# Eight chunks a ring block instead of six, and the 84 left-over buckets among the last blocks

**Profiler page.** How to read it: one execution, slowest core, us unless ns; L and a number is a source line. 1 busy time by engine, 2 the same in 40 slices (tenths; PEclk the granted TensorE clock), 3 DMA queues, 4 the chain that set the end, 5 groups by cost and what they waited for, 6 DMA issues and landing times.

```text
span 75.0 us, 911 instructions
## 1 busy us (share of the span) xinstructions
PE 50.4 (67%) x312; PEld 16.4 (22%) x312; DVE 44.3 (59%) x47; ACT 1.9 (3%) x3; POOL 35.9 (48%) x38
## 2 busy tenths in 40 slices
PE   0076959486683929295775939293957789999930
PEld 0011203030211213030302112130302132228920
DVE  4462709285664929193755739191937588999150
ACT  6000000000000000000000000000000000003000
POOL 6102409376573919294765839192846663300000
PEclk9999999999999999999999999999999999999999
DMA  0999999999999999999999999999999999999402
GB/s 17 391 418 435 442 413 435 450 405 435 442 413 442 435 405 450 405 442 442 405 435 420 420 450 413 428 442 405 442 423 412 426 413 401 399 390 391 134 0 70
DMA packets 3941, 28.95 MB, mean 386 GB/s; under 512 B 444, under 2 KB 868, under 8 KB 2020
## 3 DMA queue, kind: packets, MB, share of 16 engines
q1 hardware_dynamic: 3796, 28.87, 92.3%
q10 hardware_dynamic: 144, 0.07, 0.3%
HBM read 28.80 MB, written 0.13 MB: 386 GB/s over the span
## 4 chain that ended last, share of the span: by engine, by line
DMA 73%; PE 15%; SPq 5%; issue 2%; DVE 1%; DVEq 0%
DMA ring<-packed_dram 45%; DMA shrinking<-packed_dram 28%; PE products L153 10%; PE by_row L161 5%; SPq L129 2%; SPq L137 2%; SPq L127 1%; SPq L133 1%; DVE result L258 0%; DVE scale L253 0%; DVE positive L245 0%; DVE inverse L247 0%; SPq L130 0%; DVEq L252 0%; DVEq L244 0%
## 5 line engine op out<-in xcount | busy, mean ns | idle before, releaser
L153 PE MATMUL products<-ring 128*64 128x512 f32 x144 | 33.5, 601 | 15.7 <-DMA ring<-packed_dram 15.7
L208 DVE TENSOR_TENSOR lane_acc<-ring,lane_acc 128x1024 f32<-128x1024 f32 x24 | 29.5, 1229 | 20.9 <-DMA ring<-packed_dram 20.4
L282 POOL TENSOR_TENSOR pool_acc<-ring,pool_acc 128x512 f32<-128x512 f32 x24 | 30.6, 1277 | 20.5 <-DMA ring<-packed_dram 19.6
L153 PEld LDWEIGHTS products<-ring 128*64 128x64 f32 x144 | 9.3, 136 | 40.5 <-DMA ring<-packed_dram 26.8
L153 PE MATMUL products<-head 128*64 128x512 f32 x12 | 5.4, 1029 | 4.9 <-DMA head<-packed_dram 4.9
L208 DVE TENSOR_TENSOR lane_acc<-shrinking,lane_acc 128x1024 f32<-128x1024 f32 (+1 forms) x7 | 7.5, 1076 | 1.5 <-DMA shrinking<-packed_dram 1.3
L153 PE MATMUL products<-shrinking 128*64 128x512 f32 x28 | 7.5, 603 | 0.7 <-DMA shrinking<-packed_dram 0.7
L208 DVE TENSOR_TENSOR lane_acc<-head,lane_acc 128x1024 f32<-128x1024 f32 (+1 forms) x3 | 3.2, 1051 | 3.0 <-DMA head<-packed_dram 3.0
L282 POOL TENSOR_TENSOR pool_acc<-shrinking,pool_acc 128x512 f32<-128x512 f32 x2 | 2.6, 1282 | 2.4 <-DMA shrinking<-packed_dram 2.4
L282 POOL TENSOR_TENSOR pool_acc<-head,pool_acc 128x512 f32<-128x512 f32 x1 | 1.3, 1273 | 4.8 <-DMA head<-packed_dram 4.8
L153 PEld LDWEIGHTS products<-shrinking 128*64 128x64 f32 x28 | 2.0, 135 | 6.3 <-DMA shrinking<-packed_dram 4.3
(11 more groups left out here) (19 smaller groups left out, 6.3 us busy)
## 6 DMA issues: line engine op xcount, KB each, us to landing
ring<-packed_dram SPq DMA_DIRECT2D x12, 1728.0 KB, 13.5
shrinking<-packed_dram SPq DMA_DIRECT2D x1, 1440.0 KB, 16.5
tail<-packed_dram SPq DMA_DIRECT2D x5, 288.0 KB, 21.3
head<-packed_dram SPq DMA_DIRECT2D x1, 1152.0 KB, 5.6
shrinking<-packed_dram SPq DMA_DIRECT2D x1, 1152.0 KB, 18.9
shrinking<-packed_dram SPq DMA_DIRECT2D x2, 576.0 KB, 20.3
head<-packed_dram SPq DMA_DIRECT2D x1, 576.0 KB, 3.4
shrinking<-packed_dram SPq DMA_DIRECT2D x1, 288.0 KB, 21.1
```

The costliest lines, as they stand in the source:

```text
L153: return nc.tensor.matmul(products[DIM * tile:DIM * (tile + 1), :], chunk[:, 0:DIM], chunk[:, DIM:], start=False, stop=False, skip_group_c ...
L208: nc.vector.tensor_tensor(lane_acc[:, 0:lanes, :], chunks, lane_acc[:, 0:lanes, :], ALU.add).then_inc(vector_added, 1)
L282: nc.gpsimd.tensor_tensor(pool_acc[:, :], chunk, pool_acc[:, :], ALU.add).then_inc(pool_added, 1)
```

**Old kernel.**

- median of 3 runs: 77.41 us (77.27 to 77.51)
- profiled execution, its own time: 77.33 us
- span in the trace of that execution: 75.0 us
- busy: TensorE matmul, VectorE, GpSimd: 50.4 us, 44.3 us, 35.9 us
- moved by DMA: 28.95 MB, mean 386 GB/s over the span

**Computes.**

```python
# r_inputs: 512 x 12500, f32, uniform in 0..1; embeddings: 12500 x 64, f32
out = jnp.matmul(inputs, embeddings)
s = jnp.sum(inputs, axis=-1, keepdims=True)
out = jnp.where(s > 0, out / s, jnp.zeros_like(out))
```

**Change tried.** The ring has three slots of eight chunks, gone through three times: the same 72 chunks in nine blocks. The shrinking blocks are 6, 4, 2 and 1. The 84 left-over buckets are loaded ahead of the block of 2 and multiplied like the chunks there, embeddings held, into column half 0; GpSimd adds them to the sums. The tail by row has six single chunks, of which the last is loaded in two halves. VectorE takes 6 of a ring block's 8 chunks, 4 of 6 and 2 of 4, GpSimd the others. The sums' multiplies come after four tail chunks instead of three, and four semaphore counts of the setup are gathered into one, which TensorE awaits at its start.

```diff
-CHUNKS = 6
-SLOTS = 4
+CHUNKS = 8
+SLOTS = 3
 ROUNDS = 3
-SHRINKING = [5, 4, 2, 2, 1]
+SHRINKING = [6, 4, 2, 1]
-TAIL = 5
+TAIL = 6
+REST_AHEAD_OF = 2
-VECTOR_CHUNKS = {6: 4, 5: 4, 4: 3, 2: 2, 1: 1}
+VECTOR_CHUNKS = {8: 6, 6: 4, 4: 2, 2: 2, 1: 1}
+PREPARATIONS = 4
...
# loads
             for i, n in enumerate(SHRINKING):
+                if i == REST_AHEAD_OF:
+                    sp.dma_start(rest[0:REST, :], packed[TAIL_END:BUCKETS, :]).then_inc(rest_loaded, 16)
...
-            for c in range(TAIL):
+            for c in range(TAIL - 1):
                 at = SHRINKING_END + c * P
                 sp.dma_start(tail[:, c, 1:], packed[at:at + P, :]).then_inc(tail_loaded[c], 16)
+            at = TAIL_END - P
             cut = DIM + TILE_ROWS
-            sp.dma_start(rest[0:REST, 1:1 + cut], packed[TAIL_END:BUCKETS, 0:cut]).then_inc(rest_loaded[0], 16)
-            sp.dma_start(rest[0:REST, 1 + cut:], packed[TAIL_END:BUCKETS, cut:]).then_inc(rest_loaded[1], 16)
+            sp.dma_start(tail[:, TAIL - 1, 1:1 + cut], packed[at:at + P, 0:cut]).then_inc(last_loaded[0], 16)
+            sp.dma_start(tail[:, TAIL - 1, 1 + cut:], packed[at:at + P, cut:]).then_inc(last_loaded[1], 16)
...
# TensorE
-            pe.wait_ge(products_cleared, 1)
+            pe.wait_ge(prepared, PREPARATIONS)
...
             for i, n in enumerate(SHRINKING):
+                if i == REST_AHEAD_OF:
+                    pe.wait_ge(rest_loaded, 16)
+                    multiply(rest[0:REST, :], 0)
                 pe.wait_ge(shrinking_loaded[i], 16)
                 for c in range(n):
                     mm = multiply(block_chunk(i, c), (FIRST_SHRUNK[i] + c) % TILES)
             mm.then_inc(products_done, 1)
...
-            add_tail(1, 3)
+            add_tail(1, 4)
             pe.wait_ge(lanes_summed, 2)
             for half in range(TILES):
                 add_by_row(half, lane_sum, tail[:, 0, 0:1])
-            add_tail(3, TAIL)
+            add_tail(4, TAIL - 1)
             for half in range(TILES):
-                pe.wait_ge(rest_loaded[half], 16)
-                add_by_row(half, rest[0:REST, 1 + DIM:], rest[0:REST, 0:1 + DIM]).then_inc(half_done, 1)
+                pe.wait_ge(last_loaded[half], 16)
+                add_by_row(half, tail[:, TAIL - 1, 1 + DIM:],
+                           tail[:, TAIL - 1, 0:1 + DIM]).then_inc(half_done, 1)
...
# GpSimd
             for i, n in enumerate(SHRINKING):
+                if i == REST_AHEAD_OF:
+                    adds += 1
+                    pool.wait_ge(rest_loaded, 16)
+                    nc.gpsimd.tensor_tensor(pool_acc[0:REST, :], rest[0:REST, DIM:], pool_acc[0:REST, :],
+                                            ALU.add).then_inc(pool_added, 1)
+                    pool.wait_ge(pool_added, adds)
```

More of the change, by code:

```diff
@@ L51 @@
 RING_POOL = CHUNKS - VECTOR_CHUNKS[CHUNKS]
-POOL_ADDS = OPENING_POOL + ROUNDS * SLOTS * RING_POOL + sum(n - VECTOR_CHUNKS[n] for n in SHRINKING)
+POOL_ADDS = OPENING_POOL + ROUNDS * SLOTS * RING_POOL + sum(n - VECTOR_CHUNKS[n] for n in SHRINKING) + 1
 def weighted_mean_kernel(nc, packed, out):
@@ L74, in weighted_mean_kernel @@
         tail = sb("tail", [P, TAIL, 1 + WIDTH])
-        rest = sb("rest", [P, 1 + WIDTH])
+        rest = sb("rest", [P, WIDTH])
         identity = sb("identity", [P, DIM])
@@ L92, in weighted_mean_kernel @@
         shrinking_loaded = [sem(f"shrinking_loaded{i}") for i in range(len(SHRINKING))]
-        tail_loaded = [sem(f"tail_loaded{c}") for c in range(TAIL)]
-        rest_loaded = [sem(f"rest_loaded{half}") for half in range(TILES)]
+        rest_loaded = sem("rest_loaded")
+        tail_loaded = [sem(f"tail_loaded{c}") for c in range(TAIL - 1)]
+        last_loaded = [sem(f"last_loaded{half}") for half in range(TILES)]
         slot_used = [sem(f"slot_used{s}") for s in range(SLOTS)]
-        products_cleared = sem("products_cleared")
-        by_row_cleared = sem("by_row_cleared")
+        prepared = sem("prepared")
         sums_cleared = sem("sums_cleared")
@@ L103, in weighted_mean_kernel @@
         identity_step = sem("identity_step")
-        ones_set = sem("ones_set")
         scale_cleared = sem("scale_cleared")
@@ L187, in _ @@
             mm.then_inc(products_done, 1)
-            pe.wait_ge(by_row_cleared, 1)
-            pe.wait_ge(ones_set, 2)
             add_tail(0, 1)
-            pe.wait_ge(identity_step, 1 + TILES)
             for half in range(TILES):
@@ L210, in add @@
                 dve.wait_ge(vector_added, adds)
-            nc.vector.memset(products[:, :], 0.0).then_inc(products_cleared, 1)
+            nc.vector.memset(products[:, :], 0.0).then_inc(prepared, 1)
+            nc.vector.memset(by_row[:, :, 0:TILE_GROUPS * (DIM + 1)], 0.0).then_inc(prepared, 1)
             nc.vector.memset(lane_acc[:, :, :], 0.0).then_inc(sums_cleared, 1)
-            nc.vector.memset(by_row[:, :, 0:TILE_GROUPS * (DIM + 1)], 0.0).then_inc(by_row_cleared, 1)
             dve.wait_ge(sums_cleared, 1)
@@ L286, in _ @@
             nc.gpsimd.memset(identity[:, :], 0.0).then_inc(identity_step, 1)
-            nc.gpsimd.memset(tail[:, :, 0:1], 1.0).then_inc(ones_set, 1)
-            nc.gpsimd.memset(rest[:, 0:1], 1.0).then_inc(ones_set, 1)
+            nc.gpsimd.memset(tail[:, :, 0:1], 1.0).then_inc(prepared, 1)
             nc.gpsimd.memset(scale[:, :], 0.0).then_inc(scale_cleared, 1)
@@ L293, in _ @@
                                         base=-DIM * t, pattern=[[-1, DIM]],
-                                        channel_multiplier=1).then_inc(identity_step, 1)
+                                        channel_multiplier=1).then_inc(identity_step if t + 1 < TILES else prepared, 1)
             pool.wait_ge(pool_cleared, 1)
```

**Effect.** New time over old: 1.0061, so slower.

The changed kernel takes 78.02 us (median of 20 runs, 77.54 to 78.61), the kernel before 77.51 us beside it (77.27 to 78.47): ratio 1.0061, 95% interval 1.0042 to 1.0080. So it is slower, by 0.5 us; the middle half of its times spreads over 0.4 us, that of the kernel before over 0.2. The traced span grew by more than the time, from 75.1 us (the usual span of the kernel before beside the experiments) to 76.1 us (median of the 20 runs).

A forecast was written before the change was run, and what follows sets the result against it. The prediction took loads to bound the middle (433 GB/s) and TensorE the end. Earlier landing, -0.3 and -0.25 us, plus later products, +0.9, summed to +0.35 us: 77.7 us, range 77.0 to 78.15.

The forecast's parts named there:

- first step: At the kernel's end, TensorE alone holds the chain of waits, 1.84, 0.56 and 3.29 us; left-over rows are read without a wait.
- second step: Behind the four-chunk block, two chunks run alone in their column half; products end 2.0 us after the last landing: +0.9 us.
- strongest way to a faster end: Behind the four-chunk block, the 84 buckets' matmul overlaps its neighbours; 0.9 us shrinks to 0.2, giving 77.05 us (faster: 0.26).
- third step: Before the products end, the last shrinking chunk lands earlier: 0.3 us from fewer ring blocks, 0.25 us from 44 fewer buckets.

**Why the prediction was right in the number and half right in the reason.**

**The main cause of the 0.5 us is an instruction fetch that collides with the last loads.** Near the end a block of 16 KB of instructions is fetched over one of the 16 DMA engines that bring the data, and takes 1.1 us of it. Before the change it started at 70.48 us, when the loads were nearly all sent. In the changed kernel it started at 69.74 us; one engine brought its part of the fifth single chunk late, and TensorE stood still for 0.71 us until 71.99. In each of the six traces with a fetch among the loads, one part of sixteen (or fourteen) of the last loads landed 1.0 to 1.7 us behind the others; in the three with the fetch behind them none was late by more than 0.3 us. The proof goes both ways. The kernel before with nothing altered but 39 idle instructions ahead, which fetched one block at 64.16 us, among the loads, and another at 73.75, behind all of TensorE's work, took 78.86 instead of 77.56 us, with a wait of 1.42 us. The changed kernel with a shorter TensorE program (it multiplies the first two chunks of a block again and again and leaves the products of the others out), which moved the fetch to 70.70 us, took 77.50 us (ratio 0.9990 to the kernel before) and waited for nothing. The Trainium skill ("Runtime: NRT & Kernel Launch", Instruction fetch mechanics) says that instructions are refilled in blocks of 16 KiB by a DMA queue of the engine's own, at a cost that is "mostly hidden". The trace agrees on the block (one packet, 0.02 MB); hidden it was only where the loads were nearly all sent.

**The prediction's first step, that TensorE sets the end, failed.** The prediction took over from the kernel before that the last rows are read without a wait, and let the end follow the products. In the changed kernel a load set the end. With the column halves swapped alone the products ended 0.5 us earlier, and the time stayed at 77.99 us, since the wait grew to 1.07 us.

**Its second step, that chunks alone in their column half end the products late, held.** It gave TensorE 4.7 us from the landing of the block of four to the end of the products; TensorE took 4.5 (63.77 to 68.28), without a pause. With the halves swapped the same stretch took 4.0 us. So the two lone chunks cost 0.5 us there; the prediction had put the gain of pairing them at 0.7. In the time this shows once the fetch is out of the way: swapping the halves then took it from 77.50 to 76.80 us, 0.7 us (0.5 us when each is set against the kernel before beside it). So the strongest way to a faster end, put at 77.05 us on the condition that the left-over buckets' matmul overlaps its neighbours, was a real one; the kernel as changed was not on it.

**The third step, that the last chunk for the products lands 0.55 us earlier (0.3 us for fewer rows and 0.25 us for less data), failed.** It landed at 66.66 us, in the kernel before at 66.61. The saving on rows is not clear of the scatter: the last ring block landed at 56.52 to 56.84 us in the six traces with eight chunks a block, at 56.74 and 56.82 in those of the kernel before, without and with the 39 idle instructions. What was saved on data was lost where the 84 left-over buckets come: from 63 to 64 us the changed kernel moved 251 GB/s and the kernel before 415. With the 84 buckets last again that stretch ran at 396 GB/s.

**Why the number came out all the same: by luck.** The forecast of 77.7 us let the products end 0.35 us later, from a landing 0.55 us earlier and 0.9 us more work behind it. They ended 0.54 us later, from a landing 0.05 us later and 0.5 us more behind it (1.62 instead of 1.13 us), so two misses nearly cancelled. The wait of 0.71 us, which the forecast did not have, came on top, and the time outside the traced span was some 0.4 us shorter. The two costs don't add up either, since each hides behind the other: with the fetch among the loads swapping the halves gained nothing (77.99 us), and with the halves swapped moving the fetch gained 1.2 us (77.99 to 76.80). Without both costs the change is worth about -0.7 us in time (76.80 against 77.47), but only -0.2 us in the traced span (74.9 against 75.1). These are differences between runs of which some multiplied the same chunks again and again, so they hold for the time, to some 0.2 us.

**What stays open:** what places the start of a fetch. With 39 more instructions there were two, at 64.16 and 73.75 us, where one at about 69.8 had been expected, and which of them is the former one at 70.48 us is not known; about 70 fewer instructions moved it by 1.0 us. When a fetch was asked for is not in the trace. Also, the time exceeds the traced span by 2.3 us in the kernel before and by 1.8 to 1.95 us in the changed kernel and all its variants, the one with the ring of before and the one with the left-over buckets last among them; these 0.4 us were not explained.

**What to carry to other kernels.**

When the chain ends on a load whose engines have nearly all gone idle (a DMA share near one sixteenth), look in the queues for an instruction packet just ahead. Here the length of TensorE's program alone decided which loads the fetch hit, and an edit of the order of work had moved it unseen. Move the fetch (shorten or pad the program) before judging the edit itself. And where matmuls share the array by column halves, keep neighbours in opposite halves across block borders and odd blocks too; one chunk in the same half as the next, and so two without a partner, cost 0.5 to 0.7 us here.

**What the runs showed that was not expected.**

- The DMA engine that is held up did not catch up: with the fetch at 64.16 us its part of every later load of whole chunks landed 1.3 to 1.8 us behind the other fifteen. TensorE's wait of 1.42 us for the first of them ended at 67.32, and the kernel took 1.3 us longer.
- The load of 84 buckets among loads of 128 slowed the stretch around it to 251 GB/s, with the DMA share at 1.07, so the engines were busy, not idle; in the five other runs with this order the same microsecond had 300 to 336 GB/s. Here are the windows from 62 to 65 us of the changed kernel, and the middle one of the kernel before. The Trainium skill ("DMA: Bandwidth & Descriptors", Why a DMA increments its semaphore by 16 and not by 1) says that a load uses the largest number of engines up to 16 that divides its slowest dimension, which is 14 for 84. The trace agrees: 14 parts of this load landed between 63.99 and 64.60 us, against 16 of a whole chunk. Whether that is the reason for the slow stretch was not tried.

```profile
62.00:63.00 1.00, 1.00 (x8) 0.29 (x4) 1.00 (x1) 0.00 (x0) 0.92 (x2) 1.00 0.91 362
63.00:64.00 1.00, 0.74 (x6) 0.20 (x4) 0.36 (x2) 0.00 (x0) 0.51 (x2) 1.00 1.07 251
64.00:65.00 1.00, 1.00 (x6) 0.29 (x4) 1.00 (x1) 0.00 (x0) 1.00 (x1) 1.00 0.99 376
...
63.00:64.00 1.00, 1.00 (x7) 0.40 (x8) 0.91 (x1) 0.00 (x0) 0.87 (x1) 1.00 1.03 415
```
